# The tower kernel: the last tile's layer 2 in two column halves, and the order of the work in the head

## The edit

- The last tile's layer 2 is computed in two halves of 128 columns, each in a PSUM bank of its own, and each half has its own bias, product and accumulation on VectorE; the two partial columns are added by two accumulating matmuls in place of the transpose. The last tile's z1 goes to a bank of its own, and ScalarE drains z2 before z1 is complete.
- The dense rows' work (one repeating matmul, 16 small matmuls, their drains, one block of four warm-up instructions) leaves the head ahead of W2's transposes. The repeating matmul now comes just before the first picks, the 16 matmuls between the first tile's moments and the second tile's picks; the drains follow. The bf16 parts lie in another buffer. The second warm-up block, ahead of the second tile's moments, has 6 matmuls in place of 12.
- VectorE's `cells_unused` and the first fold move ahead, `split_tables` follows them, and the block diagonals' ones are written by ScalarE.
- In each tile from the second on, ScalarE writes the diagonals in the order au of half 0, t, au of half 1, and the moments of half 0 wait for the first two only.

```diff
...
@@ -175,12 +180,19 @@
         emb_p = ps("emb_p")
         t_p = hot_p[:, 0:GT * BT]
 
+        def last_h2(half):
+
+            return (hot_p, h2_bank)[half][:, 0:P]
+
+
+        def z1_of(k):
+            return emb_p[:, 0:P] if k == TILES - 1 else z1_bank[:, 0:P]
+
+
         def view(base, off, *dims):
             return bass.AP(base.tensor, base.offset + off, [list(base.ap[0])] + [list(d) for d in dims])
 
         HIGH = 1
-
-        cin_halves = cin.bitcast(BF16)
 
         def upper_half(words, *dims):
 
...
@@ -272,11 +288,10 @@
         MADE_H0, MADE = MADE_AU + MADE_T, 2 * (MADE_AU + MADE_T) + Q
 
         DIAG = 3 * Q
-        N_INIT = Q + 1
         N_CONSTS = 1 + len(RUNS)
         N_W1, N_GW = 21, 3
         N_FOLD, N_FOLD_T, N_FOLD_CROSS = 35, 16, 17
-        WARM_UP = (8, 4, 2, 12)
+        WARM_UP = (8, 4, 6)
         N_HOT = CH + MORE
         N_UNUSED, N_DENSE = 4, 6
         N_SPLIT, N_RUNS = PARTS - 1, len(RUNS)
@@ -334,13 +349,13 @@
                 sp.wait_ge(gram_out, k * 16 + 16)
                 sp.dma_start(gram[0:G0, 0, :], rows[0:G0, :]).then_inc(gram_in, 16)
                 sp.dma_start(gram[N_AU:G1, 1, :], rows[G0:GT * T0, :]).then_inc(gram_in, 16)
+                if k + 2 < TILES:
+
+                    spread_ids(sp, k + 2, ids_rest[:, k * NX * P:(k + 1) * NX * P])
                 if k == 0:
 
                     sp.wait_ge(w_parts, 2)
                     sp.dma_start(wt2[:], w_top2.rearrange("(c p) n -> p c n", p=P)).then_inc(wt2_in, 16)
-                if k + 2 < TILES:
-
-                    spread_ids(sp, k + 2, ids_rest[:, k * NX * P:(k + 1) * NX * P])
             sp.wait_ge(y_copied, 1)
             sp.dma_start(out.rearrange("(t b) a -> t (b a)", b=P), y_rows).then_inc(y_out, 16)
             sp.wait_ge(y_out, 16)
...
@@ -489,19 +505,8 @@
                 dve.wait_ge(drained, F_PICK)
                 fold(*FOLD_TT)
 
-            def ones_row(tile):
-                at = tile * 2 * UB * RS + R_ONE
-                nc.vector.memset(view(pairs[:].rearrange("p u b r -> p (u b r)"), at, [RS, 2 * UB]),
-                                 1.0).then_inc(init_ready, 1)
-
-            def ones(tile):
-                dve.wait_ge(odd_zeroed if tile else zeroed, UNITS // 2)
-                blocks = block_e[:, 2 * tile:2 * tile + 2].rearrange("p u b q f -> p (u b q f)")
-                for q in range(Q):
-                    nc.vector.memset(view(blocks[q * K:(q + 1) * K], q * QS, [Q * QS, 2 * UB], [QS - 1, 2]),
-                                     1.0).then_inc(init_ready, 1)
-                ones_row(tile)
-                dve.wait_ge(init_ready, (tile + 1) * N_INIT)
+            def ones_row(u, n):
+                nc.vector.memset(view(pairs_flat[u], R_ONE, [RS, n * UB]), 1.0).then_inc(init_ready, 1)
 
             def split_tables():
                 dve.wait_ge(raw_in, (NX + 1) * 16)
...
@@ -621,26 +626,38 @@
                 add_parts(k)
                 transpose_t(k)
                 products_t(k, 0)
+                if k == 1:
+
+                    dve.wait_ge(ring_full, F_DENSE + 4)
+                    ones_row(3, 1)
                 products_au(k, 1)
                 products_t(k, 1)
 
             one_hot(0)
-            ones(0)
-            cells_unused()
+            ones_row(0, 2)
+            dve.wait_ge(drained, F_CIN_A)
+            fold(*FOLD_AA_U)
             split_tables()
             fold_weights()
             make_tile(0)
             one_hot(1)
 
+            dve.wait_ge(hot_ready, 2 * N_HOT)
+            ones_row(2, 1)
             dense_weights_left()
-            dve.wait_ge(hot_ready, 2 * N_HOT)
-            ones(1)
             for k in range(1, TILES):
                 make_tile(k)
                 if k + 1 < TILES:
                     one_hot(k + 1)
             output(TILES - 2)
-            output(TILES - 1)
+            for half in range(2):
+                cols = slice(half * P, (half + 1) * P)
+                at = (TILES - 1) + half * TILES
+                dve.wait_ge(h2_full, TILES + half)
+                nc.vector.tensor_tensor(last_h2(half), last_h2(half), bias2[:, cols], ALU.add).then_inc(h2_biased, 1)
+                dve.wait_ge(h2_biased, TILES + half)
+                nc.vector.scalar_tensor_tensor(last_h2(half), last_h2(half), 0.0, wt3[:, cols], ALU.max, ALU.mult,
+                                               accum_out=y_sb[:, at:at + 1]).then_inc(y_ready, 1)
 
         @block.tensor
         def _(pe):
...
@@ -670,20 +687,6 @@
                                           view(ident[0:NX * TILES, :], x * TILES + k, [0, XP]), ids_t[:],
                                           start=True, stop=True)
                 mm.then_inc(ring_full, 1)
-
-            pe.wait_ge(w_dense_in, 16)
-            pe.wait_ge(w_ready, 3)
-            nc.tensor.matmul(h2_bank[0:DR, 0:N1], w_repeat, w_dense, start=True, stop=True).then_inc(w_repeated, 1)
-            pe.wait_ge(dense_parts, N_DENSE)
-            for n in range(4):
-                bank = ring_bank(F_DENSE + n)
-                for i in range(4):
-                    c, k = n // 2, n % 2 * 4 + i
-                    mm = nc.tensor.matmul(bank[0:DR, i * P:(i + 1) * P],
-                                          view(cin_halves, ((T0 + k) * RW + R1) * 2 + c * DR, [1, DR]),
-                                          upper_half(ident[:], (1, P)), start=True, stop=True)
-                mm.then_inc(ring_full, 1)
-            warm_up(WARM_UP[2])
             pe.wait_ge(w2_in, 16)
             w2v = w2_raw.rearrange("h (i l) -> h i l", l=NF)
             for n in range(F_W2T, F_GW):
@@ -707,7 +710,6 @@
             def pick_rows(k):
                 if k == 0:
                     pe.wait_ge(split, N_SPLIT)
-                    pe.wait_ge(w_copied, 1)
                 pe.wait_ge(hot_ready, (k + 1) * N_HOT)
                 if k:
                     pe.wait_ge(picked, k * N_RUNS)
@@ -729,7 +731,7 @@
             def moments(k, h):
                 u = k % 2 * 2 + h
 
-                pe.wait_ge(diag_ready, 2 * Q if k == 0 and h == 0 else k * DIAG + DIAG)
+                pe.wait_ge(diag_ready, k * DIAG + (2 * Q if h == 0 else DIAG))
                 pe.wait_ge(pairs_ready, k * MADE + (MADE, MADE_H0)[h == 0])
                 for s, (stationary, b0, nb) in enumerate(PLAN):
                     bank = ring_bank(half_fill(k, h) + s)
@@ -766,15 +768,31 @@
                                               stop=(c == len(chunks) - 1))
                     mm.then_inc(ring_full, 1)
 
+            def dense_inputs():
+                pe.wait_ge(dense_parts, N_DENSE)
+                for n in range(4):
+                    bank = ring_bank(F_DENSE + n)
+                    for i in range(4):
+                        c, k = n // 2, n % 2 * 4 + i
+                        mm = nc.tensor.matmul(bank[0:DR, i * P:(i + 1) * P],
+                                              view(dense_cols, (2 * k + c) * DR, [1, DR]),
+                                              upper_half(ident[:], (1, P)), start=True, stop=True)
+                    mm.then_inc(ring_full, 1)
+
             def sums(k):
                 pe.wait_ge(drained, half_end(k, 1))
                 for c, v in enumerate(CW):
                     rhs = m1[:, (1 + v) * P:(2 + v) * P] if v < NF else m2[:, (v - NF) * P:(v - NF + 1) * P]
                     mm = nc.tensor.matmul(z2_bank[:, 0:P], cubic_w[:, c, :], rhs, start=(c == 0), stop=(c == NV - 1))
-                nc.tensor.matmul(z1_bank[:, 0:P], gram_w[:, 0, :], m1[:, 0:P], start=True, stop=False)
+                if k == TILES - 1:
+
+                    mm.then_inc(z2_full, 1)
+                    pe.wait_ge(pairs_ready, TILES * MADE)
+                z1 = z1_of(k)
+                nc.tensor.matmul(z1, gram_w[:, 0, :], m1[:, 0:P], start=True, stop=False)
                 pe.wait_ge(gram_in, k * 32 + 32)
-                nc.tensor.matmul(z1_bank[:, 0:P], gram_w[0:G0, 1, :], gram[0:G0, 0, :], start=False, stop=False)
-                nc.tensor.matmul(z1_bank[:, 0:P], gram_w[0:G1, 2, :], gram[0:G1, 1, :],
+                nc.tensor.matmul(z1, gram_w[0:G0, 1, :], gram[0:G0, 0, :], start=False, stop=False)
+                nc.tensor.matmul(z1, gram_w[0:G1, 2, :], gram[0:G1, 1, :],
                                  start=False, stop=True).then_inc(z_full, 1)
 
             def layer1(k):
@@ -812,29 +830,48 @@
                                           start=(c == 0), stop=(c == C1 - 1))
                 mm.then_inc(h2_full, 1)
 
+
+            pe.wait_ge(w_dense_in, 16)
+            pe.wait_ge(w_ready, 3)
+            nc.tensor.matmul(h2_bank[0:DR, 0:N1], w_repeat, w_dense, start=True, stop=True).then_inc(w_repeated, 1)
             pick_rows(0)
             pe.wait_ge(no_cells, N_UNUSED)
             cubic_weights()
-            pe.wait_ge(init_ready, N_INIT)
+            pe.wait_ge(init_ready, 1)
+            pe.wait_ge(ones_ready, Q)
             moments(0, 0)
             moments(0, 1)
```

(111 more changed lines are left out.)

## The computation

```
def _cin_layer(x_prev, x0, W, b):
    return jnp.einsum('bik,bjk,hij->bhk', x_prev, x0, W) + b[None, :, None]
e = jnp.stack([tbl_0[ids[:, 0]], ..., tbl_25[ids[:, 25]]], axis=1)   # (1024, 26, 32)
x1 = _cin_layer(e, e, W1, b1)            # 128 rows
x2 = _cin_layer(x1, e, W2, b2)           # 128 rows
z = jnp.sum(jnp.concatenate([x1, x2], axis=1), axis=-1)              # (1024, 256)
h = jnp.concatenate([z, dense_ctx], axis=1)                          # (1024, 272)
h = jnp.maximum(h @ W_top1 + b_top1, 0.0)                            # 512
h = jnp.maximum(h @ W_top2 + b_top2, 0.0)                            # 256
y = h @ W_top3                                                       # (1024, 1)
```

## Baseline

| what | value |
|---|---|
| time, median of 3 runs (lowest, highest) | 258.53 us (257.02, 261.24) |
| the profiled execution's own time | 258.64 us |
| its span in the profile | 256.8 us |
| TensorE matmul busy (share of the span) | 251.2 us (98%) |
| VectorE busy | 209.9 us (82%) |
| ScalarE busy | 170.9 us (67%) |
| GpSimd busy | 159.4 us (62%) |
| the chain that ended last: TensorE, ScalarE | 81%, 16% |
| TensorE idle before the moments' matmuls (L739), in all | 0.4 us |
| ScalarE drains of a moments bank, mean (L897; L903; L907) | 530; 296; 428 ns |

### One profiled run, no edit

One profiled execution on the slowest core, in us unless ns is written; L12 is line 12 of the kernel. 1 busy time (PEld: TensorE's weight loads), 2 busy tenths in 40 slices (PEclk: granted clock), 3 DMA queues, 4 the chain that ended last, 5 costly groups with the idle time before them and its releaser, 6 DMA issues.

```text
span 256.8 us, 6236 instructions
## 1 busy us (share of the span) xinstructions
PE 251.2 (98%) x2535; PEld 244.4 (95%) x2535; DVE 209.9 (82%) x430; ACT 170.9 (67%) x388; POOL 159.4 (62%) x168
## 2 busy tenths in 40 slices
PE   7999999999999999999999999999999999999995
PEld 7799999999999999999999999999999999999994
DVE  5887899999997999799989997899879996950101
ACT  5476629978767496749674967496749674976402
POOL 4778977777777777777777777777777760000000
PEclk9869999999999999999999999999999999999999
DMA  7681000013610240024112411241015111000000
GB/s 206 205 207 24 10 10 15 15 15 68 128 15 16 45 68 13 15 44 72 14 15 41 73 16 13 40 76 15 15 34 81 13 16 17 14 0 3 13 15 1
DMA packets 17916, 11.04 MB, mean 43 GB/s; under 512 B 6166, under 2 KB 17360, under 8 KB 17760
## 3 DMA queue, kind: packets, MB, share of 16 engines
q1 hardware_dynamic: 11728, 7.95, 11.4%
q0 software_dynamic: 5120, 2.63, 10.0%
q10 hardware_dynamic: 1040, 0.07, 0.3%
HBM read 9.95 MB, written 0.68 MB: 41 GB/s over the span
## 4 chain that ended last, share of the span: by engine, by line
PE 81%; ACT 16%; issue 1%; DVE 0%; POOL 0%; POOLq 0%; DVEq 0%
PE ring L739 36%; PE z_bank L773 11%; ACT block_e L880 10%; PE h_bank L811 6%; PE hot_p L722 5%; ACT block_e L887 4%; PE ring L703 4%; PE ring L798 3%; PE ring L800 3%; PE z_bank L650 3%; PE ring L765 2%; PE ring L722 1%; PE ring L692 1%; PE ring L786 1%; PE ring L669 1%
## 5 line engine op out<-in xcount | busy, mean ns | idle before, releaser
L364 POOL DMA_INDIRECT rows_e<-in_tbl_dram,ids_all x160 | 158.5, 991 | 51.0 <-issue 48.5
L739 PEld LDWEIGHTS ring<-block_e,pairs 128*80 128x80 f32 (+1 forms) x1024 | 95.8, 172 | 1.8 <-ACT block_e L887 1.4
L739 PE MATMUL ring<-block_e,pairs 128*80 128x44 f32 (+1 forms) x1024 | 96.8, 260 | 0.4 <-ACT early L897 0.2
L568 DVE TENSOR_TENSOR pairs<-emb_p,emb_t 128x512 f32<-128x512 f32 (+1 forms) x48 | 63.5, 1355 | 0.3
L773 PE MATMUL z_bank<-early,cubic_w 128*128 128x128 f32 x496 | 57.1, 276 | 0.0
L773 PEld LDWEIGHTS z_bank<-early,cubic_w 128*128 128x128 f32 x496 | 56.1, 192 | 0.1
L897 ACT ACTIVATE early<-ring 128x432 f32<-128x432 f32 x64 | 33.7, 530 | 15.4 <-PE ring L739 14.4
L880 ACT ACTIVATE block_e<-emb_t 32x256 f32<-32x256 f32 x64 | 42.1, 659 | 1.4
L529 DVE TENSOR_SCALAR cin<-cin,row_f 125x768 bf16<-125x768 f32 (+1 forms) x60 | 32.4, 625 | 0.2
L903 ACT ACTIVATE early<-ring 64x160 f32<-64x160 f32 x64 | 19.0, 296 | 17.9 <-PE ring L739 17.5
L568 DVE TENSOR_TENSOR pairs<-hot_p,emb_t 128x800 f32<-128x800 f32 (+1 forms) x32 | 28.2, 932 | 0.3
(11 more groups left out here) (113 smaller groups left out, 280.1 us busy)
## 6 DMA issues: line engine op xcount, KB each, us to landing
rows_e<-in_tbl_dram,ids_all POOLq DMA_INDIRECT x160, 2.4
cin<-gram_rows SPq DMA_DIRECT2D x6, 375.0 KB
cubic_w<-in_L_rec_W_dram SPq DMA_DIRECT2D x1, 1664.0 KB, 7.8
wt<-in_W_top_dram SPq DMA_DIRECT2D x2, 512.0 KB
parts<-in_tbl_dram SPq DMA_DIRECT2D x6, 125.0 KB
gram_rows<-early SPq DMA_DIRECT2D x8, 80.0 KB
gram<-gram_rows SPq DMA_DIRECT2D x8, 56.0 KB
early<-in_L_rec_W_dram SPq DMA_DIRECT2D x1, 338.0 KB, 3.5
```

Of the source, the lines that this page charges most:

```text
L364: nc.gpsimd.indirect_dma_start(out=rows_e[:, k % 2, f * K:(f + 1) * K], out_offset=None, in_=tables[f], in_offset=bass.IndirectOffsetOnAxi ...
L568: nc.vector.tensor_tensor(dst, in0, in1, ALU.mult).then_inc(pairs_ready, 1)
L739: mm = nc.tensor.matmul(bank[0:rows, to:to + Q * cols], pairs[:, u, b, r0:r0 + rows], view(block_flat[u], b * Q * QS + f0, [QS, Q], [1, co ...
```

## Expected

TensorE, busy 98% of the span, was taken to bound the kernel. Head -3.2 us, steady tiles next to nothing and end -0.5 us made -3.7 us from 258.5 us: 254.8 us predicted, range 252.0 to 258.2 us.

## On the chip

Run time went down by 1.0%.

The changed kernel takes 255.75 us (median of 4, 254.29 to 256.07) against 259.04 us (median of 4, 257.02 to 261.24): ratio 0.9895, 95% interval 0.985 to 0.9939. Its profiled execution took 256.02 us, with a span of 254.1 us (256.8 us before).

The account below looks back on a forecast made before the run.

Parts of the forecast that it names:

- a term put at next to nothing: Steady tiles: the new order of diagonals gives next to nothing, since all idle time before the moments' matmuls is 0.4 us.
- the head: Work ahead of the steady tiles: -4.3 + 0.8 + 1.6 - 1.3 = -3.2 us, the last from halving the second warm-up.
- the end: After the steady tiles: hidden or shorter VectorE passes and z2's earlier drain, together -0.5 us.
- VectorE following TensorE to within a microsecond: Head: picks, cubic weights and ScalarE's first diagonals start some 3.4 us earlier; VectorE's reordered folds follow to within a microsecond.
- The dense block's removal: Head: the dense rows' block, 1.44 + 1.86 + 0.96 = 4.26 us on the chain, leaves it.
- the repeating matmul: Ahead of the first picks: it comes back there for about 0.8 us at full clock.
- the small matmuls: Behind the first tile's moments: 16 matmuls return for about 1.0 us, plus some 0.6 us waiting for a bank's drain.
- z2's earlier drain: End of the kernel: draining z2 earlier gives 0.25 us.
- the two halves: End: the first half's two VectorE passes hide, the second half's take some 0.55 us instead of 0.87 us.
- The way to end slower: W2 products: clock stays at about half through their 9.0 us, adding 9 us, about 264 us; slower by over 2%: 0.06.

## Review

### Why the prediction was right, and which parts of it were wrong

The total was right: 254.8 us were predicted, with a gain of 3.7 us. The kernel went from 259.04 to 255.75 us, and by the ratio of 0.9895 (0.985 to 0.9939) the gain is 2.7 us, as much as the span lost. Most of the terms were not right, so part of this is luck: a term put at next to nothing gave 1.8 us, and the head and the end gave less than forecast.

**The main cause.** The gain has two parts of about equal size. The new order of the diagonals shortens each tile from the third on by 0.31 us, 1.8 us over six tiles in the traces: with that order alone the kernel before took 257.01 us against 258.52, ratio 0.993 (0.9879 to 0.9981), which is 1.8 us, and a tile went from 25.96 to 25.65 us. Everything else together, measured as the changed kernel with the old order put back, took 256.79 us against 258.67, ratio 0.9943 (0.9909 to 0.9978), which is 1.5 us; in the traces this comes from the shorter head, since the new end is worth 0.1 us. The head's share varies from one execution to the next with the moment at which gathered rows arrive: the second half of tile 1's moments (tile 1 is the second) started 0.8 us earlier than before in one profiled execution of the changed kernel and, with the old order, 2.3 us in another.

**The step that failed: "the new order of diagonals gives next to nothing, since all idle time before the moments' matmuls is 0.4 us".** The wrong row was read, although the forecast itself put ScalarE's diagonals on the chain just ahead of the moments. The page of the kernel before has two groups for that line, the matmuls and their weight loads:

```profile
L739 PEld LDWEIGHTS ring<-block_e,pairs 128*80 128x80 f32 (+1 forms) x1024 | 95.8, 172 | 1.8 <-ACT block_e L887 1.4
L739 PE MATMUL ring<-block_e,pairs 128*80 128x44 f32 (+1 forms) x1024 | 96.8, 260 | 0.4 <-ACT early L897 0.2
```

The weight loads idle 1.8 us, 1.4 us of it ended by the t diagonals (L887). The start of a tile's moments in that kernel's timeline shows why the matmul's row hides this:

```profile
145.49 2.00 ACT L887 ACTIVATE block_e<-emb_t 32x160 f32<-32x160 f32 x4
...
147.09 0.39 PE L777 MATMUL z_bank<-gram,gram_w 112*128 112x128 f32 x2
...
147.54 5.98 PEld L739 LDWEIGHTS ring<-block_e,pairs 128*128 128x128 f32 x64 [0.26 <-ACT block_e L887]
147.54 6.10 PE L739 MATMUL ring<-block_e,pairs 128*128 128x108 f32 x64
```

and in the changed kernel:

```profile
143.43 2.77 ACT L927 ACTIVATE block_e<-emb_t 32x256 f32<-32x256 f32 x4
...
145.76 0.39 PE L795 MATMUL z_bank<-gram,gram_w 112*128 112x128 f32 x2
145.88 5.99 PEld L741 LDWEIGHTS ring<-block_e,pairs 128*128 128x128 f32 x64
145.99 6.00 PE L741 MATMUL ring<-block_e,pairs 128*128 128x108 f32 x64
```

Before, the first matmul of the moments starts 0.45 us after the last pair of the sums, since ScalarE's last t diagonal ends at 147.49 us; after, it starts 0.23 us behind that pair, its weights loaded meanwhile, while ScalarE still writes the diagonals of the moments' second half, which are needed only 8 us later. The 64 matmuls then take 6.00 us in place of 6.10, so the tile gains 0.22 and 0.10 us there, which makes up its 0.31 us. The record of the last pair ends at 147.48 us, so the matmul row shows next to no idle time; the start-to-start distances do. The Trainium skill ("Perfetto Trace Analysis", section "Tensor Engine Instruction (MATMUL, LD_WEIGHTS)") says that the profiler estimates the end of a TensorE instruction from its size and an SBUF delay and does not observe it; its section "Identifying the Most-Contended Engine" says that the matmuls' busy share is not a good measure of how close TensorE is to its roofline, and recommends the weight loads' share beside the share of peak FLOPs. The trace agrees in that the two rows differ: 98% and 95% of the span busy, and 0.4 and 1.8 us idle before the moments. With the new order alone the weight loads' 1.8 us fell to 0.4 us, which is 1.4 of the 1.8 us that the tiles gave back.

**The head: -3.2 us were forecast, with VectorE following TensorE to within a microsecond.** TensorE gained more than forecast: it came to the W2 products, its stage behind W2's transposes, 6.06 us earlier (13.45 us in place of 19.51). The dense block's removal was put at 4.3 us and brought the transposes forward by 4.76 us (14.07 to 9.31 us); besides, they ran at a granted clock of 1.00 and not 0.70 and took 4.14 us in place of 5.44. The returning work cost a little more than forecast: the repeating matmul 1.0 us (22.41 to 23.43 us; 0.8 forecast), the small matmuls 1.8 us with their wait for a drain (54.52 to 56.30 us; 1.6 forecast), of which the idle part was 0.65 us (0.6 forecast). VectorE's folds followed too: they were done at 29.0 us in place of 32.5. But its next work did not, the first transposes of gathered rows:

```profile
32.53 0.76 DVE L559 STREAM_TRANSPOSE emb_t<-rows_e 128x256 f32<-128x256 f32 x2
```

So they start in the kernel before; in the changed kernel they start at 31.23 us, only 1.3 us earlier, as the first tile's rows are gathered by GpSimd one instruction after another from 4.4 us on, a stream that the change does not bring forward (it started at 4.2 us before). VectorE stood 2.21 us waiting for them, and 1.69 us for the second tile's. Without the first tile's gathers the changed kernel took 252.95 us, and its second half of tile 1's moments started 4.1 us earlier than before the change instead of 0.8: this wait is what the forecast left out. A smaller loss, 0.7 us in tile 1 (8.92 us from its first moments to their second half; 8.18 or 8.19 us in the six other profiled executions), goes with the late t rows as well: the t diagonals are late there, and with the second half's diagonals behind them they delay the drains that TensorE needs.

The kernel before has the same limit in the runs in which its clock does not fall. Without the first tile's gathers it took 258.46 to 258.79 us in runs at a mean granted clock of 0.985, as much as with them (258.54 to 258.69), but 255.04 to 255.61 us in runs at 1.000, where it takes 256.67 to 258.70 us with them.

The Trainium skill ("Perfetto Trace Analysis", section "DMA Instruction — SWDGE (GPSIMD)") says that GpSimd's record of such a transfer ends when its descriptors are written, not when the data has moved. The trace agrees: the last t gather of the second tile starts on GpSimd at 59.05 us, and is busy there for 0.95 us, but the chain gives the transfer 6.11 us to the rows' arrival at 65.16.

**The end: -0.5 us were forecast.** It gave 0.1 us. Up to the start of the last TensorE work the sum came out (251.60 against 254.65 us, 3.05 us earlier, where the last sums had started only 2.60 us earlier: 0.45 us gained), but not as forecast: layer 2 started 9.95 us behind the last sums in place of 10.33, so z2's earlier drain, with z1 in a bank of its own, gave 0.38 us (0.25 forecast), and the two halves gave 0.07 us (0.3 forecast). And the two accumulating matmuls, which the sum left out, take 0.63 us from their start to the start of ScalarE's last drain, where the transpose took 0.31 us:

```profile
254.65 0.29 PE z_bank L837
...
254.96 0.27 ACT emb_t L966
```

So it ends in the kernel before; in the changed kernel the two matmuls start at 251.60 us and the drain at 252.23.

**The way to end slower, a clock at half through the W2 products**, did not occur: the granted clock was 1.00 from 9.31 to 22.50 us.

### What to carry to other kernels

Idle time of a pipelined TensorE is read from its weight loads and from start-to-start distances, not from the matmul rows: 1.4 us in all stood in the one and were missing in the other. When one engine's head is shortened, list the streams that start at a fixed time and run at a pace of their own (here gathers from 4.4 us on): the others can come forward only as far as those allow. Where a profile and the times disagree, compare the granted clock of the profiled execution with that of the other runs. A last step that is split needs its merge in the sum; here the merge took back two thirds of the gain.

### What the runs showed of the hardware that was not expected

- A TensorE whose records show no gap can be granted about half its clock, and not in every execution. In the kernel before it was busy for all 4.30 us from 10.0 to 14.3 us, with the dense rows' matmuls (16 rows by 80 columns of weights, then 16 small bf16 ones) and a short warm-up, at a granted clock of 0.56, so for most of the stretch at the lower of its two levels, 1.2 GHz. W2's transposes, which follow alone from 14.07 us on, began at 0.50 and had 1.00 from 17.5 us. In the profiled execution of the kernel before with the new diagonals the same stretch had 0.60, but the clock was back to 0.97 in the one that followed, and the head was 1.4 us quicker. In the profiled execution with that block moved behind the first moments the clock was 1.00 throughout the head. But 12 of 25 runs of the kernel before had a mean granted clock of 0.999 or 1.000 with the block in its place, so the block does not bring the clock down each time; what decides was not tried.
- Once a late gather was followed by a lower clock. In the profiled execution of the changed kernel with the old end, where VectorE waited 3.58 us for rows, TensorE stood still for 1.93 us ahead of the first moments, and from 43.0 to 47.0 us its granted clock was 0.57.
- The changed kernel's time scatters with the gathers: with them its 4 runs spread over 1.8 us (254.29 to 256.07), without the first tile's over 0.5 us (252.72 to 253.19).
- Some gathers take GpSimd 1.5 to 2.9 us in place of 0.95. In the changed kernel these are the four issued from 19.96 to 27.27 us; without the first tile's gathers it is again the four issued from 19.87 to 27.30 us, though they then belong to the second tile. In other executions single ones took longer: 5.22 us in the kernel before (issued at 28.21 us), 5.79 us in the changed kernel with the old end (24.09 us). What slows them is open.
